# A 3x3 depthwise convolution in seven channel tiles: the seventh tile's taps done by VectorE in a pair with the sixth, instead of by ScalarE and GpSimd

## The chip, the cores and the metric

The kernel runs on one core of one Trainium2 chip. The metric is the device time of one execution in microseconds (us). The engines that matter are TensorE (PE in the profile, with its weight loads as PEld), VectorE (DVE), ScalarE (ACT), GpSimd (POOL) and SyncE (SP), which issues the DMAs. The engines run on their own and meet at semaphores.

## The reference

Two layers, each with a residual, work on `x` of shape (4, 384, 64, 64). Layer 0 is attention over 4096 positions. Layer 1 is a state-space block, and the change lies in it: a projection of the group-normed input, a 3x3 depthwise convolution over 896 channels, SiLU, and a chunked scan.

```python
zxbcdt = useq @ in_proj_w.T
z = zxbcdt[..., :D_INNER]                         # 768 channels
xBC = zxbcdt[..., D_INNER:D_INNER + CONV_DIM]     # 768 + 64 + 64 channels
dt = jax.nn.softplus(zxbcdt[..., D_INNER + CONV_DIM:] + dt_bias)
xBC = jax.lax.conv_general_dilated(xBC, kern, (1, 1), 'SAME', ..., feature_group_count=CONV_DIM) + conv_b
xBC = jax.nn.silu(xBC).reshape(B, L, CONV_DIM)
...
y = _chunk_scan(x, dt, A, Bm, Cm) + D[None, None, :, None] * x
mu = jnp.mean(y, axis=-1, keepdims=True)
var = jnp.var(y, axis=-1, keepdims=True)
y = (y - mu) / jnp.sqrt(var + EPS) * norm_w + norm_b
y = y * z
out = y @ out_proj_w.T
```

## The kernel before, in words

The four samples run one after the other. For each, layer 0 runs first; layer 1 then goes over the 4096 positions in 8 blocks of 512 positions (8 image rows). Channels lie on the 128 partitions, so the 896 convolved channels are 7 tiles. `ORDER` puts the tile with B and C first, so place j = 0 is that tile and places j = 1 to 6 are the six x tiles.

The convolution of a block is made one block ahead, in pieces between the other work of the block before it. For each tile ScalarE copies the projection out of PSUM into `pre` (line 766) and writes the centre tap with the bias into `acc` (line 770). The 8 other taps are added one by one. For places 0 to 5 VectorE does it, with one instruction for a tap: `scalar_tensor_tensor`, acc = pre * weight + acc, on 128x512 (line 1224). The list `CONV` says in which order: places 0 and 1 take turns, places 2 and 3 take turns, then place 4 alone, then place 5 alone. A tap waits for the one before it on the same tile (`step.join`); where two tiles take turns it waits for the last but one, so that two may overlap. For place 6 ScalarE writes the product of a tap into one of two buffers (`conv_act`, line 781) and GpSimd adds it into `acc` (`conv_pool`, line 963), 8 times.

A block is eight units (four chunks of 128 positions, two halves of the heads) and then a norm, gate and output part. Each engine's program is written out by hand in its order. On VectorE unit u is `unit_a_dve` (lines 1290, 1295), `unit_b_dve` of the unit before (lines 1306, 1313) and then the taps from `CONV_AT[u]` to `CONV_AT[u+1]` of the next block. After the units come the step-size chain (lines 1244 to 1276), taps, the reciprocal (line 1352) and scaling (line 1357), taps, the gate (line 1365), and then three groups of taps with the three residual additions (line 1371) between and behind them. On TensorE the end of a block is the output projection (line 607) in 36 instructions, 12 for each residual addition. It goes on at once with the next block's small matmuls (lines 506 to 531), where line 528 waits for the first exponential of ScalarE (line 700), and then with the scan matmuls (546 to 555) and the next projections (line 482). On ScalarE the start of a block is the SiLU of the places 1 to 6 (line 759), each waiting for its tile's last tap, then two copies, the load of the exponential's table, and the exponentials. On GpSimd the block begins with `carry_pool` (line 972), which moves the two lowest rows of `pre`, and ends with `diag_pool` (line 950) and `conv_pool`.

The first block of a sample has a prologue, in which all its taps are done in one go. The eighth block of a sample has no next block, so no taps run in it.

Of the kernel before, what the change touches and what calls it, by code (L numbers as in the profile page):

```python
# [16 lines left out]
ALU = mybir.AluOpType  # L17
ACT = mybir.ActivationFunctionType
AX = mybir.AxisListType

B, C, H, W = 4, 384, 64, 64
# [3 lines left out]
TB = 512  # L25
NB = L // TB
ROWS = TB // W
# [8 lines left out]
XT_ = (DI + 2 * NS) // P  # L36
DIN = 2 * DI + 2 * NS
CH = 128
NC = TB // CH
HP = NT // 2  # L40
NU = 2 * NC
# [11 lines left out]
ORDER = (XT_ - 1, *range(XT_ - 1))  # L53

TAPS = (0, 1, 2, 3, 5, 6, 7, 8)
CONV = [(j, k) for js in ((0, 1), (2, 3), (4,), (5,)) for k in range(len(TAPS)) for j in js]
VT = XT_ - 1


V_BN1, V_LN, V_BN2, V_CW, V_CB, V_NW, V_NB, V_D, V_DTB, V_AL = 0, 12, 14, 26, 89, 96, 102, 108, 114, 115  # L60
# [50 lines left out]
ONE = 1  # L111
# [19 lines left out]
def program(nc, x, vecs, wqkv, wproj, win, wdt, wout, consts, constb, out):  # L131
    ctx = ExitStack()
    with ctx:
# [14 lines left out]
        vec = sb("vec", [P, NV])  # L148
# [34 lines left out]
        def shaped(v, *dims):  # L183
            names = "abcd"[:len(dims)]
            return v.rearrange(f"p ({' '.join(names)}) -> p {' '.join(names)}", **dict(zip(names, dims)))
# [23 lines left out]
        pre = shaped(take(XT_ * (ROWS + 2) * WP), XT_, ROWS + 2, WP)  # L209
        acc = shaped(take(XT_ * TB), XT_, TB)  # L210
        xbc = shaped(take(XT_ * TB), XT_, TB)
        y_sb = shaped(take(NT * TB), NT, TB)
        both = take(4 * HP * CH * 2)
# [8 lines left out]
        sum3 = shaped(both_x, HP, TB)  # L222

        tap_prod = [both[:, n:n + TB] for n in (2 * HP * CH, 6 * HP * CH)]
        c_dup = take(TB)
# [22 lines left out]
        beta_mm beta_ready w_scaled row0_mm row0_done row0_carried top_clear bottom_clear state_clear  # L248
        pj_mm pj_read0 pj_read1 centre_done conv_done tap_ready tap_added silu_done carried bc_dup
        small_mm small_copied xt_mm xdt_ready e_mm exp_done xw_ready cd_ready sdec_ready att_ready  # L250
# [4 lines left out]
        s = {n: sem(n) for n in names}  # L255
# [5 lines left out]
        def own(eng):  # L261

            eng.sem_inc(s["waited"], 1)
# [413 lines left out]
        def block_act(act, b, i, nxt, step):  # L677
# [60 lines left out]
            for half in range(2):  # L738
# [4 lines left out]
                if nxt:  # L743
                    t = 5 + half
                    take_pre(act, b, i, G + 1, t, item(f"a{t}", nxt), nxt)
            if nxt:
                conv_act(act, G + 1)

        def silu(act, G, j):
            if j == 0:  # L750
                act.wait_ge(s["small_mm"], ONE + NC * G)
            if j == 1:
                act.wait_ge(s["gated"], ONE + NT * G)
            if j < VT:
                act.wait_ge(s["conv_done"], ONE + VT * G + j + 1)
            else:
                act.wait_ge(s["tap_added"], ONE + len(TAPS) * (G + 1))
            t = ORDER[j]
            nc.scalar.activation(xbc[:, t, :], acc[:, t, :], ACT.Silu).then_inc(s["silu_done"], 1)

        def take_pre(act, b, i, G1, j, at0, rows):
# [10 lines left out]
                                 scale=vec[:, V_CW + 9 * t + 4:V_CW + 9 * t + 5]).then_inc(s["centre_done"], 1)  # L772

        def conv_act(act, G1):

            t = ORDER[VT]
            act.wait_ge(s["sum2_ready"], ONE + G1)
            for k, tap in enumerate(TAPS):
                dy, dx = tap // 3, tap % 3
                act.wait_ge(s["tap_added"], ONE + len(TAPS) * G1 + max(k - 1, 0))  # L780
                nc.scalar.activation(shaped(tap_prod[k % 2], ROWS, W), pre[:, t, dy:dy + ROWS, dx:dx + W],  # L781
                                     ACT.Identity, scale=vec[:, V_CW + 9 * t + tap:V_CW + 9 * t + tap + 1])\
                    .then_inc(s["tap_ready"], 1)

# [55 lines left out]
        def _(act):  # L840
# [9 lines left out]
            with act.Fori(0, B) as b:  # L850
# [69 lines left out]
                for t in range(XT_):  # L920
                    take_pre(act, b, -1, b * NB, t, PER + 2 + t, ROWS)
                conv_act(act, b * NB)
                silu(act, b * NB, 0)
# [30 lines left out]

        def conv_pool(pool, G1):

            t = ORDER[VT]
            pool.wait_ge(s["centre_done"], ONE + XT_ * (G1 + 1))
            for k in range(len(TAPS)):
                pool.wait_ge(s["tap_ready"], ONE + len(TAPS) * G1 + k + 1)  # L960
                if k:
                    pool.wait_ge(s["tap_added"], ONE + len(TAPS) * G1 + k)
                nc.gpsimd.tensor_tensor(acc[:, t, :], acc[:, t, :], tap_prod[k % 2], ALU.add)\  # L963
                    .then_inc(s["tap_added"], 1)

        def carry_pool(pool, G1):

            pool.wait_ge(s["conv_done"], ONE + G1 * VT)
            own(pool)
            pool.wait_ge(s["tap_ready"], ONE + len(TAPS) * G1)  # L970
            own(pool)
            nc.gpsimd.tensor_copy(pre[:, :, 0:2, :], pre[:, :, ROWS:ROWS + 2, :]).then_inc(s["carried"], 1)

        def block_pool(pool, b, i, nxt, step):
# [59 lines left out]
            if nxt:  # L1034
                diag_pool(pool, G + 1, 0, NC)
                conv_pool(pool, G + 1)

# [4 lines left out]
        def _(pool):  # L1042
# [3 lines left out]
            with pool.Fori(0, B) as b:  # L1046
# [24 lines left out]
                diag_pool(pool, b * NB, 0, NC)  # L1071
                conv_pool(pool, b * NB)
                with pool.Fori(0, NB - 2) as i:
# [139 lines left out]
        def conv_dve(dve, G1, lo, hi, step):  # L1213

            for j, k in CONV[lo:hi]:
                t, last, alone = ORDER[j], k == len(TAPS) - 1, j >= 4
                if k == 0:
                    dve.wait_ge(s["centre_done"], ONE + XT_ * G1 + j + 1)
                else:

                    step.join(0 if alone or (last and j % 2 == 1) else 1)
                dy, dx = TAPS[k] // 3, TAPS[k] % 3
                a = shaped(acc[:, t, :], ROWS, W)
                ins = V.scalar_tensor_tensor(a, pre[:, t, dy:dy + ROWS, dx:dx + W],  # L1224
                                             vec[:, V_CW + 9 * t + TAPS[k]:V_CW + 9 * t + TAPS[k] + 1], a, ALU.mult,
                                             ALU.add)
                if last:
                    ins.then_inc(s["conv_done"], 1)
                else:
                    step(ins)  # L1230
# [86 lines left out]

        CONV_AT = [0, 0, 0, 4, 8, 12, 16, 20, 25]
        DT_AT = 4

        def block_dve(dve, b, i, nxt, step):
# [25 lines left out]
            if nxt:  # L1347
                dt_end(dve, G + 1, step)
                conv_dve(dve, G + 1, CONV_AT[NU], 32, step)
            at0 = item("m2", nxt)  # L1350
# [8 lines left out]
            if nxt:  # L1359
                conv_dve(dve, G + 1, 32, 34, step)  # L1360
            for t in range(NT):
# [13 lines left out]
            if nxt:  # L1375
                conv_dve(dve, G + 1, 34, 40, step)
                residual(0)
                conv_dve(dve, G + 1, 40, 44, step)
                residual(1)
                conv_dve(dve, G + 1, 44, len(CONV), step)  # L1380
                residual(2)
            else:
                for m in range(CT):
                    residual(m)

        QKV_STEPS = 6
        ATT_FIRST, ATT_STEPS, ATT_LAST = 3, 6, 6
        BLK_STEPS = 7 * VT + DT_STEPS
        V_GN0 = 24 + GN_STEPS
# [157 lines left out]
```

## Time and profile before

| | |
|---|---|
| three runs | 6720.56, 6720.56 and 6724.87 us, median 6720.56 |
| span of the profiled execution | 6720.8 us |
| PE, DVE, ACT, POOL busy | 79%, 72%, 40%, 37% of the span |
| instructions of line 1224 | 1536, 1721.7 us busy together |
| instructions of line 963 | 256, 387.4 us busy together |

The span of the profiled execution is its own time to within what the profile shows, and 0.2 us from the median. Line numbers are those of the kernel before. Times in rows of the timeline are in us from the start of the span. A timeline row gives start, length, engine, line, operation, tiles and count, and in brackets how long the engine was idle before it and what ended that.

### The profile page before, as it was taken

What the parts mean: (1) busy time and instruction counts of PE and PEld (TensorE: products, weight loads), DVE (VectorE), ACT (ScalarE), POOL (GpSimd) and SP (SyncE); (2) the same over time, 40 slices, a digit from 0 to 9 for tenths busy, and PEclk for the clock granted to TensorE, in tenths of its full rate; (3) what the DMA queues carried; (4) which work ended last, traced back from release to release, by engine and by line L of the source; (5) the groups of instructions that cost most, each with busy time, mean ns of one, the idle gap of its engine ahead of it and who ended that gap; (6) DMA issues with size and microseconds to landing.
All of it is one profiled execution on the core that took longest, in us unless ns stands there. A gap on an engine that the chain in (4) does not pass through costs nothing.

```text
span 6720.8 us, 71653 instructions
## 1 busy us (share of the span) xinstructions
PE 5292.5 (79%) x18392; PEld 2469.6 (37%) x18392; DVE 4816.8 (72%) x6149; ACT 2685.2 (40%) x4314; POOL 2454.9 (37%) x2136
## 2 busy tenths in 40 slices
PE   4998687777599868777759987877875997787787
PEld 1334343343133434334313343433431344343343
DVE  6553888877655488887765548888876554889887
ACT  3444343443244434344324443434432444333443
POOL 0002455555000245555500024555550002455554
PEclk8998788888699878888869987888886998888888
DMA  1000000000100000000010000000001000000000
GB/s 70 0 0 0 8 6 8 8 10 7 58 0 0 0 8 6 8 9 8 7 58 0 0 0 8 6 8 11 6 9 57 0 0 2 7 6 8 11 7 12
DMA packets 22401, 73.92 MB, mean 11 GB/s; under 512 B 3056, under 2 KB 3280, under 8 KB 20048
## 3 DMA queue, kind: packets, MB, share of 16 engines
q1 hardware_dynamic: 22224, 71.89, 2.9%
q8 instruction: 70, 1.15, 0.1%
q14 instruction: 107, 0.88, 0.0%
HBM read 38.33 MB, written 25.17 MB: 9 GB/s over the span
## 4 chain that ended last, share of the span: by engine, by line
PE 45%; DVE 30%; issue 16%; ACT 4%; POOL 2%; DMA 1%; DVEq 1%; ACTq 0%; SPq 0%; POOLq 0%
PE ps L445 13%; DVE arena L1224 10%; PE ps L607 4%; PE ps L418 4%; PE ps L482 4%; PE ps L392 4%; PE ps L429 3%; PE ps L546 2%; PE ps L549 2%; DVE arena L1244 2%; DVE arena L1148 2%; DVE arena L1342 1%; DVE arena L1306 1%; DVE arena L1352 1%; DVE arena L1313 1%
## 5 line engine op out<-in xcount | busy, mean ns | idle before, releaser
L1224 DVE SCALAR_TENSOR_TENSOR arena<-arena,vec 128x512 f32<-128x512 f32 x1536 | 1721.7, 1162 | 32.3 <-DVE x_sample L1371 12.9
L445 PE MATMUL ps<-arena 128*97 128x512 f32 x2048 | 1056.4, 599 | 31.2 <-ACT arena L882 31.2
L1157 DVE TENSOR_REDUCE maxes<-ps 128x1 f32<-128x512 f32 x1024 | 674.3, 687 | 433.9 <-PE ps L392 426.5
L882 ACT ACTIVATE arena<-ps 128x512 f32<-128x512 f32 x1024 | 607.0, 596 | 830.9 <-PE ps L429 828.8
L1059 POOL TENSOR_TENSOR x_sample<-x_sample,arena 128x512 f32 x96 | 121.6, 1267 | 2100.8 <-ACT arena L873 2100.8
L607 PE MATMUL ps<-arena,w_out 128*128 128x512 f32 x1152 | 568.4, 657 | 291.9 <-DVE arena L1365 291.9
L482 PE MATMUL ps<-x_sample,w_in 128*128 (+2 forms) x1344 | 631.6, 617 | 30.6 <-ACT arena L714 30.6
L583 PE MATMUL ps<-x_sample,w_in 128*128 (+1 forms) x1152 | 622.0, 691 | 7.6 <-DVEq L1346 7.6
L963 POOL TENSOR_TENSOR arena<-arena 128x512 f32<-128x512 f32 x256 | 387.4, 1513 | 447.5 <-ACT arena L781 415.0
L1003 POOL TENSOR_TENSOR arena<-arena 128x384 f32<-128x384 f32 x256 | 329.1, 1286 | 432.8 <-ACT arena L700 432.8
L607 PEld LDWEIGHTS ps<-arena,w_out 128*128 128x128 f32 x1152 | 241.6, 213 | 618.4 <-DVE arena L1365 352.7
L445 PEld LDWEIGHTS ps<-arena 128*97 128x97 f32 x2048 | 326.3, 165 | 350.5 <-ACT arena L882 146.4
L392 PE MATMUL ps<-arena 96*128 96x512 bf16 x1024 | 416.7, 408 | 42.5 <-SPq L268 30.7
L700 ACT ACTIVATE arena<-ps 128x384 f32<-128x384 f32 x768 | 351.5, 488 | 203.2 <-PE ps L531 110.4
L546 PE MATMUL ps<-arena 128*128 128x128 f32 x1536 | 403.1, 348 | 37.0 <-DVE arena L1306 26.0
L429 PE MATMUL ps<-arena 99*128 (+1 forms) x1024 | 386.5, 383 | 12.7 <-DVE arena L1177 12.7
L766 ACT ACTIVATE arena<-ps,beta 128x512 f32<-128x512 f32 (+1 forms) x224 | 151.6, 677 | 595.7 <-PE ps L482 589.8
L482 PEld LDWEIGHTS ps<-x_sample,w_in 128*128 128x128 f32 x1344 | 257.4, 199 | 359.2 <-issue 305.4
L583 PEld LDWEIGHTS ps<-x_sample,w_in 128*128 128x128 f32 x1152 | 254.0, 227 | 359.5 <-issue 328.8
L549 PE MATMUL ps<-arena 128*64 128x128 f32 x3072 | 376.1, 327 | 0.0
L1290 DVE TENSOR_TENSOR arena<-ps,arena 128x384 f32<-128x384 f32 x256 | 142.7, 557 | 293.6 <-ACT arena L689 234.2
L1306 DVE SCALAR_TENSOR_TENSOR arena<-arena,vec,ps 128x128 f32<-128x128 f32 x768 | 220.3, 341 | 177.5 <-PE ps L549 175.8
(172 smaller groups left out, 8614.4 us busy)
## 6 DMA issues: line engine op xcount, KB each, us to landing
x_sample<-x SPq DMA_DIRECT2D x12, 2048.0 KB, 13.5
out<-x_sample SPq DMA_DIRECT2D x96, 256.0 KB, 2.0
w_in<-win SPq DMA_DIRECT2D x4, 2496.0 KB, 22.8
arena<-arena SPq DMA_DIRECT2D x64, 128.0 KB, 2.3
w_out<-wout SPq DMA_DIRECT2D x1, 1152.0 KB, 8.3
w_proj<-wproj SPq DMA_DIRECT2D x1, 576.0 KB, 5.1
kf<-consts SPq DMA_DIRECT2D x1, 486.5 KB, 3.7
kb<-constb SPq DMA_DIRECT2D x1, 352.0 KB, 4.1
```

The source lines that it names most:

```text
L392: nc.tensor.matmul(ps[:, 2 + n % 2, :], q_st[0:QR, bass.ds(nq * TB + mt * P, P)], k_st[0:QR, kc * TB:(kc + 1) * TB], start=True, stop=True ...
L429: nc.tensor.matmul(ps[:, st % 2, :], k_st[0:KS, st * P:(st + 1) * P], q_st[0:KS, bass.ds(qb * TB, TB)], start=True, stop=True).then_inc(s[ ...
L445: mm = nc.tensor.matmul(ps[0:97, bass.ds(out_bank(qb), 1), :].rearrange("p a n -> p (a n)"), v_t[:, st - 1, :], p_sb[:, (st - 1) % 4, :], ...
L482: mm = nc.tensor.matmul(ps[:, at0 % 2, 0:n], w_in[:, k, DI + t * P:DI + (t + 1) * P], xs_[:, k, bass.ds(start, n)], start=(k == 0), stop=( ...
L546: nc.tensor.matmul(y, state[:, HP * hf + t, :], c_dec[:, d, t, :], start=True, stop=False, skip_group_check=True)
L549: mm = nc.tensor.matmul(y[64 * par:64 * par + 64, :], x_dt[:, d, t, par, :], att[:, d, par, t, :], start=False, stop=(par == 1), skip_grou ...
L583: mm = nc.tensor.matmul(ps[:, at0 % 2, :], w_in[:, k, t * P:(t + 1) * P], xs_[:, k, bass.ds(i * TB, TB)], start=(k == 0), stop=(k == CT - 1))
L607: mm = nc.tensor.matmul(ps[:, at0 % 2, :], w_out[:, t, m * P:(m + 1) * P], y_sb[:, t, :], start=(t == 0), stop=(t == NT - 1))
L882: nc.scalar.activation(p_sb[:, st % 4, :], ps[:, st % 2, :], ACT.Exp, scale=QK ** -0.5).then_inc(s["exps"], 1)
L963: nc.gpsimd.tensor_tensor(acc[:, t, :], acc[:, t, :], tap_prod[k % 2], ALU.add)\
L1157: V.tensor_reduce(maxes[:, n // NB, n % NB:n % NB + 1], ps[:, 2 + n % 2, :], AX.X, ALU.max)\
L1224: ins = V.scalar_tensor_tensor(a, pre[:, t, dy:dy + ROWS, dx:dx + W], vec[:, V_CW + 9 * t + TAPS[k]:V_CW + 9 * t + TAPS[k] + 1], a, ALU.mu ...
```

## The change

VectorE does the 8 taps of place 6 too, taking turns with place 5. The ScalarE products, the GpSimd sums, their two semaphores and the two product buffers are gone. The list of taps grows from 48 to 56, and the cut points move: before, the units 2 to 7 took 4, 4, 4, 4, 4 and 5 taps, and now 4, 5, 5, 5, 6 and 6. Behind the step-size chain there are 7 taps before and now; ahead of the gate 2 and 2; behind it, around the residual additions, 6 + 4 + 4 before and 6 + 6 + 4 now.

```diff
-CONV = [(j, k) for js in ((0, 1), (2, 3), (4,), (5,)) for k in range(len(TAPS)) for j in js]
-VT = XT_ - 1
+CONV = [(j, k) for js in ((0, 1), (2, 3), (4,), (5, 6)) for k in range(len(TAPS)) for j in js]
...
-            if nxt:
-                conv_act(act, G + 1)
...
-            if j < VT:
-                act.wait_ge(s["conv_done"], ONE + VT * G + j + 1)
-            else:
-                act.wait_ge(s["tap_added"], ONE + len(TAPS) * (G + 1))
+            act.wait_ge(s["conv_done"], ONE + XT_ * G + j + 1)
...
-                conv_pool(pool, G + 1)
...
-            pool.wait_ge(s["conv_done"], ONE + G1 * VT)
-            own(pool)
-            pool.wait_ge(s["tap_ready"], ONE + len(TAPS) * G1)
+            pool.wait_ge(s["conv_done"], ONE + G1 * XT_)
...
-                t, last, alone = ORDER[j], k == len(TAPS) - 1, j >= 4
+                t, last, alone = ORDER[j], k == len(TAPS) - 1, j == 4
...
-                    step.join(0 if alone or (last and j % 2 == 1) else 1)
+                    step.join(0 if alone or (last and j in (1, 3, 6)) else 1)
...
-        CONV_AT = [0, 0, 0, 4, 8, 12, 16, 20, 25]
+        CONV_AT = [0, 0, 0, 4, 9, 14, 19, 25, 31]
...
-                conv_dve(dve, G + 1, 34, 40, step)
+                conv_dve(dve, G + 1, 40, 46, step)
                 residual(0)
-                conv_dve(dve, G + 1, 40, 44, step)
+                conv_dve(dve, G + 1, 46, 52, step)
                 residual(1)
-                conv_dve(dve, G + 1, 44, len(CONV), step)
+                conv_dve(dve, G + 1, 52, len(CONV), step)
                 residual(2)
```

GpSimd at the end of a block, before: the four products of `diag_pool` (950), then the first of the eight sums, each waiting for ScalarE's product (`tap_ready`) and for the sum before it.

```order
L950 TENSOR_TENSOR arena<-arena,kb 92x6x128 [waits e_mm]
L950 TENSOR_TENSOR arena<-arena,kb 92x6x128 x3
L958 ISA
L960 REGISTER_ALU [waits centre_done]
L963 TENSOR_TENSOR arena<-arena 128x512 [waits tap_ready]
L960 REGISTER_ALU
L963 TENSOR_TENSOR arena<-arena 128x512 [waits tap_added,tap_ready]
```

The same place of the change (line numbers are the changed kernel's; 930 is what 950 was, 939 what 972 was): GpSimd goes from the four products to the loop's branch and then to the carry of the next block, where it waits for the taps.

```order
L930 TENSOR_TENSOR arena<-arena,kb 92x6x128 [waits e_mm]
L930 TENSOR_TENSOR arena<-arena,kb 92x6x128 x3
L1038 REGISTER_ALU
L1038 COMPARE_AND_BRANCH
L937 ISA
L939 COPY arena<-arena 128x7x132 [waits conv_done]
```

So all 8 sums have left GpSimd's queue, and nothing has come in their place. The next two show VectorE between the first two residual additions; before, it is the first four taps of place 5, each behind the one before.

```order
L1371 TENSOR_TENSOR x_sample<-ps,x_sample 128x512
L1372 ISA
L1218 REGISTER_ALU [waits out_read]
L1224 SCALAR_TENSOR_TENSOR arena<-arena,vec 128x512 [waits centre_done]
L128 REGISTER_ALU
L1224 SCALAR_TENSOR_TENSOR arena<-arena,vec 128x512 [waits steps_v]
L128 REGISTER_ALU
L1224 SCALAR_TENSOR_TENSOR arena<-arena,vec 128x512 [waits steps_v]
L128 REGISTER_ALU
L1224 SCALAR_TENSOR_TENSOR arena<-arena,vec 128x512 [waits steps_v]
```

The same place of the change, where 1189 is what 1224 was: six taps, of the places 5 and 6 in turn.

```order
L127 REGISTER_ALU [waits out_read]
L1189 SCALAR_TENSOR_TENSOR arena<-arena,vec 128x512 [waits steps_v]
L127 REGISTER_ALU
L1189 SCALAR_TENSOR_TENSOR arena<-arena,vec 128x512 [waits steps_v]
L127 REGISTER_ALU
L1189 SCALAR_TENSOR_TENSOR arena<-arena,vec 128x512 [waits steps_v]
L127 REGISTER_ALU
L1189 SCALAR_TENSOR_TENSOR arena<-arena,vec 128x512 [waits steps_v]
L127 REGISTER_ALU
L1189 SCALAR_TENSOR_TENSOR arena<-arena,vec 128x512 [waits steps_v]
L127 REGISTER_ALU
L1189 SCALAR_TENSOR_TENSOR arena<-arena,vec 128x512 [waits steps_v]
```

Two taps more stand here, and the wait for the centre taps of the places 5 and 6 has moved ahead of the first residual addition.

## Rows read from the trace of the kernel before

**Rows 1.** The page: busy time by engine, and the chain that ended last.

```profile
PE 5292.5 (79%) x18392; PEld 2469.6 (37%) x18392; DVE 4816.8 (72%) x6149; ACT 2685.2 (40%) x4314; POOL 2454.9 (37%) x2136
...
PE 45%; DVE 30%; issue 16%; ACT 4%; POOL 2%; DMA 1%; DVEq 1%; ACTq 0%; SPq 0%; POOLq 0%
```

**Rows 2.** Windows: stretch, length, busy PE, PEld, DVE, ACT, POOL, then clock, DMA.

```profile
2614.30:2744.00 129.70, 101.80 (x386) 50.64 (x386) 110.83 (x136) 52.62 (x86) 73.08 (x63) 0.86 0.02 8
...
2803.80:2843.90 40.10, 32.30 (x141) 16.47 (x139) 39.59 (x53) 10.55 (x17) 27.02 (x28) 0.83 0.00 0
```

**Rows 3.** Timeline of DVE, taps behind the gate of one block.

```profile
2746.88 8.23 DVE L1224 SCALAR_TENSOR_TENSOR arena<-arena,vec 128x512 f32<-128x512 f32 x6
...
2755.95 5.87 DVE L1224 SCALAR_TENSOR_TENSOR arena<-arena,vec 128x512 f32<-128x512 f32 x4 [0.24 <-DVE x_sample L1371]
...
2762.65 3.11 DVE L1224 SCALAR_TENSOR_TENSOR arena<-arena,vec 128x512 f32<-128x512 f32 x4 [0.23 <-DVE x_sample L1371]
```

**Rows 4.** Line 1224 in four stretches: ns least/median/most, first and last start.

```profile
L1224 DVE SCALAR_TENSOR_TENSOR arena<-arena,vec x17: 736/736/737, 2354.0 to 2364.6; 128x512 f32<-128x512 f32 x17
...
L1224 DVE SCALAR_TENSOR_TENSOR arena<-arena,vec x15: 746/752/753, 2368.0 to 2378.9; 128x512 f32<-128x512 f32 x15
...
L1224 DVE SCALAR_TENSOR_TENSOR arena<-arena,vec x4: 1636/1639/1642, 2748.4 to 2753.5; 128x512 f32<-128x512 f32 x4
...
L1224 DVE SCALAR_TENSOR_TENSOR arena<-arena,vec x4: 937/942/1426, 2804.6 to 2807.6; 128x512 f32<-128x512 f32 x4
```

**Rows 5.** Timeline of POOL behind the gate, and line 1059 in the attention part.

```profile
2748.15 13.12 POOL L963 TENSOR_TENSOR arena<-arena 128x512 f32<-128x512 f32 x8 [14.84 <-ACT arena L781]
2766.09 0.95 POOL L972 COPY arena<-arena 128x924 f32<-128x924 f32 x1 [4.82 <-DVE arena L1224]
...
L1059 POOL TENSOR_TENSOR x_sample<-x_sample,arena x96: 1260/1267/1274, 242.5 to 5637.0; 128x512 f32 x96
```

**Rows 6.** Timeline of ACT at the start of the next block.

```profile
2765.79 1.15 ACT L759 ACTIVATE arena<-arena 128x512 f32<-128x512 f32 x2 [3.62 <-DVE arena L1224]
2766.85 0.18 ACT L688 COPY arena<-ps 128x48 f32<-128x48 f32 x1
```

**Rows 7.** Timeline of PE over the same boundary between two blocks.

```profile
2744.01 17.70 PE L607 MATMUL ps<-arena,w_out 128*128 128x512 f32 x36 [9.75 <-DVE arena L1365]
...
2762.12 0.41 PE L510 MATMUL ps<-kf,arena 12*128 12x12 f32 x4
...
2769.11 0.50 PE L528 MATMUL ps<-arena,kb 92*128 92x384 bf16 x1 [5.49 <-ACT arena L700]
...
2776.30 6.62 PE L482 MATMUL ps<-x_sample,w_in 128*128 x12
```

**Rows 8.** Timeline of PE in the first block of the sample.

```profile
2382.99 0.50 PE L528 MATMUL ps<-arena,kb 92*128 92x384 bf16 x1 [14.01 <-ACT arena L700]
...
2388.49 5.42 PE L482 MATMUL ps<-x_sample,w_in 128*128 x12
```

**Rows 9.** Windows, PE alone: stretch, length, PE busy, granted clock, DMA.

```profile
2769.10:2775.90 6.80, 6.79 (x31) 0.50 0.00 0
...
2806.00:2809.40 3.40, 2.38 (x17) 1.00 0.00 0
2816.30:2819.20 2.90, 0.83 (x5) 1.00 0.00 0
```

**Rows 10.** Timeline of DVE in the units and behind the step-size chain.

```profile
2800.74 0.96 DVE L1295 TENSOR_TENSOR arena<-arena 128x768 f32<-128x768 f32 x1 [0.19 <-ACT arena L700]
2803.03 0.86 DVE L1306 SCALAR_TENSOR_TENSOR arena<-arena,vec,ps 128x128 f32<-128x128 f32 x3 [1.34 <-PE ps L549]
...
2826.66 7.42 DVE L1224 SCALAR_TENSOR_TENSOR arena<-arena,vec 128x512 f32<-128x512 f32 x5
```

**Rows 11.** Timeline of DVE in the prologue of the sample.

```profile
2332.23 47.42 DVE L1224 SCALAR_TENSOR_TENSOR arena<-arena,vec 128x512 f32<-128x512 f32 x48
```

**Rows 12.** Windows, line 607 alone: stretch, length, PE busy, clock, DMA.

```profile
2744.00:2756.30 12.30, 12.29 (x24) 0.84 0.00 0
```

More of the change, by code:

```diff
@@ L222, in program @@
         sum3 = shaped(both_x, HP, TB)
-        tap_prod = [both[:, n:n + TB] for n in (2 * HP * CH, 6 * HP * CH)]
         c_dup = take(TB)
@@ L248, in program @@
         beta_mm beta_ready w_scaled row0_mm row0_done row0_carried top_clear bottom_clear state_clear
-        pj_mm pj_read0 pj_read1 centre_done conv_done tap_ready tap_added silu_done carried bc_dup
+        pj_mm pj_read0 pj_read1 centre_done conv_done silu_done carried bc_dup
         small_mm small_copied xt_mm xdt_ready e_mm exp_done xw_ready cd_ready sdec_ready att_ready
@@ L772, in take_pre @@
                                  scale=vec[:, V_CW + 9 * t + 4:V_CW + 9 * t + 5]).then_inc(s["centre_done"], 1)
[L774 to L783, printed above, removed]
         def take_dt(act, b, i, G1, h, at0):
@@ L921, in _ @@
                     take_pre(act, b, -1, b * NB, t, PER + 2 + t, ROWS)
-                conv_act(act, b * NB)
                 silu(act, b * NB, 0)
@@ L953, in diag_pool @@
                     .then_inc(s["diag_ready"], 1)
[L955 to L964, printed above, removed]
         def carry_pool(pool, G1):
-            pool.wait_ge(s["conv_done"], ONE + G1 * VT)
-            own(pool)
-            pool.wait_ge(s["tap_ready"], ONE + len(TAPS) * G1)
+            pool.wait_ge(s["conv_done"], ONE + G1 * XT_)
             own(pool)
@@ L1071, in _ @@
                 diag_pool(pool, b * NB, 0, NC)
-                conv_pool(pool, b * NB)
                 with pool.Fori(0, NB - 2) as i:
@@ L1348, in block_dve @@
                 dt_end(dve, G + 1, step)
-                conv_dve(dve, G + 1, CONV_AT[NU], 32, step)
+                conv_dve(dve, G + 1, CONV_AT[NU], 38, step)
             at0 = item("m2", nxt)
@@ L1359, in block_dve @@
             if nxt:
-                conv_dve(dve, G + 1, 32, 34, step)
+                conv_dve(dve, G + 1, 38, 40, step)
             for t in range(NT):
@@ L1387, in program @@
         ATT_FIRST, ATT_STEPS, ATT_LAST = 3, 6, 6
-        BLK_STEPS = 7 * VT + DT_STEPS
+        BLK_STEPS = 7 * XT_ + DT_STEPS
         V_GN0 = 24 + GN_STEPS
```

## The prediction

> **What bounds the kernel now.** I read the page's busy line and its chain first [rows 1]: TensorE is busiest, and the chain that ended last is 45% TensorE and 30% VectorE, so the bound changes hands. The change touches only layer 1, so I cut one block of it into windows. The seven blocks of a sample that carry taps for a next block repeat every 129.70 us [rows 2]; four samples make 28 of them. In the second half of the units, 2803.8 to 2843.9, VectorE is busy 39.59 of 40.10 us [rows 2]: there every instruction added to it is added to the block. At the end of a block the timeline shows another order of things. TensorE ends the output projection at 2761.71 (2744.01 + 17.70) and the small matmuls of the next block at 2762.53, and then line 528 starts only at 2769.11, after 5.49 us idle [rows 7]. It waits for ScalarE, whose last two SiLUs start at 2765.79 after waiting for VectorE's last taps [rows 6], which end at 2762.65 + 3.11 = 2765.76 [rows 3]. So the taps behind the gate set the start of the next block.
>
> **Why those taps are slow.** Alone, taps of two tiles in turn follow each other every (2364.6 - 2354.0) / 16 = 0.66 us, and taps of one tile every (2378.9 - 2368.0) / 14 = 0.78 us [rows 4]. Behind the gate, while GpSimd makes its eight sums from 2748.15 to 2761.27 [rows 5], they take 1.64 us each and follow every (2753.5 - 2748.4) / 3 = 1.70 us, by finer starts 1.67 [rows 4]. The four after 2762.65, with GpSimd idle, take 3.11 us together, 0.78 each [rows 3]. The two engines take turns: a sum beside it costs a tap 1.67 - 0.66 = 1.0 us. Here a rule can be weighed. The Trainium skill (SBUF — State Buffer, Who interferes with whom) says that a VectorE instruction with two SBUF inputs contends with a GpSimd instruction that reads SBUF, and speaks of an exclusive lock for the whole instruction. A sum alone takes 1.27 us (line 1059, same shape) [rows 5]; by the rule eight would cost VectorE 10.1 us a block, by the row 8.0. The trace agrees on who collides, not on the full length.
>
> **The end of a block.** Removed are eight sums, eight products and 8 x 1.0 = 8.0 us of stalls. VectorE leaves the gate at 2746.88 [rows 3] with 16 taps instead of 14, all in turn. I follow it. Six taps end near 2746.9 + 6 x 0.66 = 2750.9. The first residual addition needs the first third of line 607. Two thirds (24 of 36) end by about 2756.6 (24 have started by 2756.3 [rows 12], one every 0.43 us), the first third about 12 x 0.43 = 5.2 us sooner, 2751.4. The addition with its gap takes 0.9: 2752.3. Six taps: 2756.3. The second addition, from 2756.6: 2757.5. Four taps, the last 0.75 long: 2757.5 + 3 x 0.66 + 0.75 = 2760.2, against 2765.76 before. The last SiLU then ends before 2761, and ScalarE's next copy waits for the small matmuls, 2762.53. From that copy to line 528 it took 2769.11 - 2766.85 = 2.26 [rows 6, 7]. So line 528 starts at 2762.6 + 2.26 = 2764.85: **-4.26 us** a block. TensorE now sets this stretch, hence a few tenths more or less on the taps do not show. If the taps went at 0.78 they would end at 2762.0 and the start would be near 2765.5, still -3.6.
>
> **The clock behind it.** Behind the 5.49 us idle TensorE runs at a granted clock of 0.50, 1.2 GHz, from 2769.1 to 2775.9 [rows 9]. From line 528 to the end of the two projections (2776.30 + 6.62 = 2782.92) it takes 13.81 us [rows 7]. In the first block of the sample, where the clock rose during it, the same rows take 2388.49 + 5.42 - 2382.99 = 10.92 [rows 8]. That stretch is TensorE's. With the change the idle is 2764.85 - 2763.6 = 1.25 us. Does the clock then stay at 2.4 GHz? Two stretches of the same small matmuls bound it: with 2.38 us busy of 3.40 it stayed; with 0.83 busy of 2.90 it fell behind the stretch [rows 9]. The new place has some 60 to 65% busy, nearer to the first. I take what the first block shows, 13.81 - 10.92 = **-2.9 us**. The ends are 0 (it falls as now) and -3.6 (no slow part at all: in the first block some 0.7 us of the loss remains).
>
> **The units.** Six taps are added: one in the units 3, 4, 5 and 7, two in unit 6. The one of unit 3 is free: before the next state update VectorE idles 0.19 and 1.34 us [rows 10], and the tap takes 0.66 to 0.86. The other five lie in the full stretch. Alone one is worth 0.66; beside the 128-column sums of GpSimd (2804.6 to 2807.6, three steps in 3.0, finer 0.86 from the second on) 0.86 [rows 4]. In unit 7 taps run at 7.42 / 5 = 1.48 because GpSimd's three step-size instructions stand beside them [rows 10], but GpSimd has a fixed amount of work there, and a tap more falls behind it. I take 3 x 0.66 + 2 x 0.86 = **+3.7 us**, ends 5 x 0.66 = 3.3 and 5 x 0.86 = 4.3. Here a rule speaks against the change. The Trainium skill (Perfetto Trace Analysis, Optimizing Scalar/DVE Operations) says that with DVE saturated it may make sense to give work to Scalar or GpSimd, the reverse of this edit; it adds that sharing between GpSimd and DVE may not help because of the read port. By its first half the edit costs time, the slower rival below; by its second half it need not.
>
> **Smaller parts.** Of the seven taps behind the step-size chain six are now of one tile: where GpSimd is not beside them 0.12 more each, one or two such: **+0.15**. The products on ScalarE are hidden before and free now. The carry (line 972) starts earlier and delays nobody. The prologue: 48 taps in 47.42 us [rows 11]. Eight sums less give -8.0; 16 taps in turn at 0.66 in place of 8 at 0.78 give +4.3: **-3.7** a sample, and the path to line 528 hangs on these taps.
>
> **Sum.** A block: -4.26 - 2.9 + 3.7 + 0.15 = -3.3. 28 x -3.3 = -93, the prologues 4 x -3.7 = -15, together -108. Against the profiled execution's span of 6720.8, which is the median of the runs shown to 0.2, that makes 6613 us.
>
> **Rivals.** (a) The clock still falls at the boundary, the gain of 2.9 is nil. [...] A block is worth -4.26 + 3.85 = -0.4, the total -11 - 15 = -26: 6695.
> (b) TensorE, which now sets the end of the block, pays for its own slow start. The 36 matmuls begin at 1.2 GHz; if the clock rises some 3.5 us later than now, seen from their start, half of that, 1.75 us, is added to each block: -1.5 x 28 - 15 = 6663. Against it: nothing says the phase must become worse.
> (c) Slower: VectorE is the bound in the units, and the five taps there cost what a tap costs beside a full GpSimd instruction, 1.67. Place: units 4 to 7. A block then is -4.26 + 8.35 + 0.15 = +4.2 without the clock's gain, 28 x 4.2 - 15 = +104: 6825. It decides for slower from 0.93 us a tap without the clock's gain, and from 1.51 with it. Against it: GpSimd's work in a unit does not grow, so an added tap can meet only what others met before.
> (d) The block's length does not move, because what the end gives the units take: only the prologue remains, 6706, hardly over the 0.2% (13 us) that a measurement here can tell.
>
> **How the numbers follow.** Forecast 0.55, (a) 0.20, (b) 0.08, (c) 0.09, (d) 0.08. The forecast's low end is -4.26 - 3.6 + 3.3 + 0.15 = -4.4 a block, 28 x -4.4 - 15 = -138: 6582; its own range is 6580 to 6650. The 80% range reaches to (a): 6578 to 6700, and leaves out (c) and (d), under 2 in 10. Faster by over 0.2% is the forecast, (a), (b) and some of (d), 0.83; within 0.2% part of (d) and a milder (c), 0.08; slower 0.09.
>
> **What the profile of the change would show.** Taps behind the gate at steps of 0.66, ending near 2760 on this block's scale, ahead of the end of line 607. Line 528 waiting about 1.2 us instead of 5.5. The clock at 1.00 from line 528 through the two projections, or else (a). Unit by unit 0.7 to 0.9 us more in the units 4 to 7. Blocks of about 126.4 us. The prologue's 56 taps in 43.7. The prediction is wrong if the clock falls all the same, if taps in the units cost above 1.5, or if another wait stands before line 528.

## The result, and the profile after

| | before | changed kernel |
|---|---|---|
| median of four runs each | 6721.16 us | 6638.16 us (6637.09 to 6656.14) |
| ratio of the runs | 1 | 0.9883, 95% interval 0.9869 to 0.9897 |
| span of the profiled execution | 6720.8 us | 6634.9 us |

The change saves 1.2%. The forecast was 6613, with a range from 6578 to 6700.

The page of the changed kernel, busy time by engine, the chain, and the taps' group:

```profile
PE 5220.4 (79%) x18392; PEld 2429.3 (37%) x18392; DVE 4786.3 (72%) x6405; ACT 2512.8 (38%) x4058; POOL 2080.8 (31%) x1880
...
PE 49%; DVE 30%; issue 13%; ACT 3%; POOL 2%; DMA 1%; DVEq 1%; ACTq 0%; SPq 0%; POOLq 0%
...
L1189 DVE SCALAR_TENSOR_TENSOR arena<-arena,vec 128x512 f32<-128x512 f32 x1792 | 1678.8, 993 | 28.9 <-DVE x_sample L1336 16.4
```

VectorE makes 256 taps more and is busy 30 us less than before [rows 1]: 1792 taps take 1678.8 us, where 1536 took 1721.7. TensorE's share of the chain is up by four points. Line 1189 is what 1224 was, 604 what 607 was, 525 what 528 was, 479 what 482 was, 751 what 759 was.

Timeline of VectorE behind the gate of one block, which answers to [rows 3]:

```profile
2722.38 4.06 DVE L1189 SCALAR_TENSOR_TENSOR arena<-arena,vec 128x512 f32<-128x512 f32 x6
...
2728.02 4.07 DVE L1189 SCALAR_TENSOR_TENSOR arena<-arena,vec 128x512 f32<-128x512 f32 x6 [0.34 <-DVE x_sample L1336]
...
2733.06 2.74 DVE L1189 SCALAR_TENSOR_TENSOR arena<-arena,vec 128x512 f32<-128x512 f32 x4 [0.22 <-DVE x_sample L1336]
2737.30 0.69 DVE L1336 TENSOR_TENSOR x_sample<-ps,x_sample 128x512 f32 x1 [1.50 <-PE ps L604]
```

Six taps take 4.06 us, 0.66 apart. Now it is the third residual addition that waits 1.50 us for TensorE. TensorE over the same boundary, answering to [rows 7]:

```profile
2719.51 17.64 PE L604 MATMUL ps<-arena,w_out 128*128 128x512 f32 x36 [10.00 <-DVE arena L1330]
...
2740.40 0.47 PE L525 MATMUL ps<-arena,kb 92*128 92x384 bf16 x1 [1.35 <-ACT arena L697]
...
2745.99 5.42 PE L479 MATMUL ps<-x_sample,w_in 128*128 x12
```

And ScalarE, answering to [rows 6]:

```profile
2735.17 1.29 ACT L751 ACTIVATE arena<-arena 128x512 f32<-128x512 f32 x2 [8.71 <-DVE arena L1189]
2738.13 0.20 ACT L685 COPY arena<-ps 128x48 f32<-128x48 f32 x1 [1.67 <-PE ps L507]
```

The SiLUs are done at 2736.46, and ScalarE then waits 1.67 us for TensorE's small matmuls. The wait has changed its owner. Line 525 starts 20.89 us after the output projection, against 25.10 before. The windows of TensorE show the granted clock (the first number behind the bracket; 1.00 is 2.4 GHz). The last row is the same stretch one block later:

```profile
2737.10:2740.40 3.30, 1.95 (x15) 1.00 0.21 79
2740.50:2743.80 3.30, 3.30 (x13) 0.50 0.00 0
2744.10:2751.30 7.20, 7.20 (x30) 1.00 0.00 0
...
2867.80:2878.20 10.40, 10.00 (x47) 1.00 0.00 0
```

It does fall to 1.2 GHz behind the 1.35 us idle, but it is back at 2.4 GHz in the third row, before line 479 starts. One block later, behind the same 1.35 us of idle time, it does not fall at all. VectorE in the units, of which unit 6 (second row) and unit 7 carry six taps:

```profile
2778.55 1.11 DVE L1203 TENSOR_SCALAR arena<-arena 92x512 f32<-92x512 f32 x1
...
2790.26 5.74 DVE L1189 SCALAR_TENSOR_TENSOR arena<-arena,vec 128x512 f32<-128x512 f32 x6
...
2799.11 7.77 DVE L1189 SCALAR_TENSOR_TENSOR arena<-arena,vec 128x512 f32<-128x512 f32 x6
```

To account for the whole I cut each of the 24 blocks that end with another tap-carrying block at three starts: the first matmul of the output projection, line 528, and the end of the next block's first two projections (line 482, 12 instructions). The means over the 24, from the starts and ends in the two timelines:

| stretch of a block | before | changed | difference | forecast |
|---|---|---|---|---|
| output projection to line 528 | 25.10 | 20.71 | -4.39 | -4.26 |
| line 528 to the end of two projections | 13.62 | 10.66 | -2.96 | -2.9 |
| from there to the next output projection | 90.67 | 95.07 | +4.40 | +3.85 |
| sum | 129.39 | 126.44 | -2.95 | -3.3 |

The last boundary of each sample goes from 89.7 to 85.7 us: -4.0. The stretch from one sample's last block to the next sample's first output projection, prologue and first units, goes from 809.1 to 809.4. 24 x -2.95 - 4 x 4.0 + 3 x 0.3 = -86, which is the difference of the spans.

### The profile page after: what moved, and what is told of

It reads as the page before. It is cut to its first block, busy times and chain, and to the rows that moved or that the text cites. A ratio compares the mean times of both kernels' runs of the same rounds, so it can differ in the third digit from the quotient of the medians.

```text
span 6634.9 us, 70907 instructions
## 1 busy us (share of the span) xinstructions
PE 5220.4 (79%) x18392; PEld 2429.3 (37%) x18392; DVE 4786.3 (72%) x6405; ACT 2512.8 (38%) x4058; POOL 2080.8 (31%) x1880
## 4 chain that ended last, share of the span: by engine, by line
PE 49%; DVE 30%; issue 13%; ACT 3%; POOL 2%; DMA 1%; DVEq 1%; ACTq 0%; SPq 0%; POOLq 0%
PE ps L442 13%; DVE arena L1189 11%; PE ps L604 8%; PE ps L415 4%; PE ps L389 4%; PE ps L479 3%; PE ps L426 3%; PE ps L543 2%; PE ps L546 2%; DVE arena L1209 2%; DVE arena L1113 2%; DVE arena L1307 1%; DVE arena L1317 1%; DVE arena L1271 1%; PE ps L487 1%
## 5 line engine op out<-in xcount | busy, mean ns | idle before, releaser
L1189 DVE SCALAR_TENSOR_TENSOR arena<-arena,vec 128x512 f32<-128x512 f32 x1792 | 1678.8, 993 | 28.9 <-DVE x_sample L1336 16.4
L479 PE MATMUL ps<-x_sample,w_in 128*128 (+2 forms) x1344 | 603.7, 595 | 31.3 <-ACT arena L711 31.3
L580 PEld LDWEIGHTS ps<-x_sample,w_in 128*128 128x128 f32 x1152 | 247.9, 223 | 353.6 <-issue 320.8
L479 PEld LDWEIGHTS ps<-x_sample,w_in 128*128 128x128 f32 x1344 | 246.1, 190 | 337.6 <-issue 283.0
L546 PE MATMUL ps<-arena 128*64 128x128 f32 x3072 | 362.2, 317 | 0.0
L711 ACT ACTIVATE arena<-ps,beta 128x512 f32<-128x512 f32 x192 | 125.2, 682 | 619.4 <-DVE arena L1271 490.6
L952 POOL TENSOR_TENSOR arena<-arena 128x128 f32<-128x128 f32 x512 | 334.3, 653 | 40.2
L543 PEld LDWEIGHTS ps<-arena 128*128 128x128 f32 x1536 | 254.9, 206 | 211.4 <-issue 147.4
```

The source lines that it names most:

```text
L479: mm = nc.tensor.matmul(ps[:, at0 % 2, 0:n], w_in[:, k, DI + t * P:DI + (t + 1) * P], xs_[:, k, bass.ds(start, n)], start=(k == 0), stop=( ...
L543: nc.tensor.matmul(y, state[:, HP * hf + t, :], c_dec[:, d, t, :], start=True, stop=False, skip_group_check=True)
L546: mm = nc.tensor.matmul(y[64 * par:64 * par + 64, :], x_dt[:, d, t, par, :], att[:, d, par, t, :], start=False, stop=(par == 1), skip_grou ...
L580: mm = nc.tensor.matmul(ps[:, at0 % 2, :], w_in[:, k, t * P:(t + 1) * P], xs_[:, k, bass.ds(i * TB, TB)], start=(k == 0), stop=(k == CT - 1))
```

## The experiments

Spans below are of the profiled executions; times are medians. Each was compared with the kernel before on its own chip, where that took 6724.5 to 6725.5 us, so kernels from different chips are best compared by their ratios. In a diff, `...` stands for code left out.

### Eight sums put back, on data that nobody uses

```diff
+        def spare_sums(pool, G1):
+            pool.wait_ge(s["centre_done"], ONE + XT_ * (G1 + 1))
+            for k in range(len(TAPS)):
+                pool.wait_ge(s["tap_added"], ONE + len(TAPS) * G1 + k)
+                nc.gpsimd.tensor_tensor(spare[0], spare[0], spare[1], ALU.add).then_inc(s["tap_added"], 1)
...
                 diag_pool(pool, G + 1, 0, NC)
+                spare_sums(pool, G + 1)
```

The scratch tiles lie where the product buffers lay, and ScalarE's last SiLU also waits for the last sum, which is then long done.

> The changed kernel with eight GpSimd sums of 128x512 put back at the end of each block and in the prologue, but on scratch data that nothing uses. VectorE keeps all its 56 taps, ScalarE makes no products. Theory (the sums slow the taps because both engines take turns): the taps behind the gate are at about 1.67 us again while the sums run, end some 7 us later, the first exponential's matmul starts about 5.7 us later, the clock falls there again (3 us more until the projections end), and the prologue is 8 us longer: 24 x 8.8 + 4 x 5.7 + 4 x 8 = +266, about 6904 us. Rival (the gain is from ScalarE's products and their waits going away, or from taking turns between two tiles): within 10 us of the changed kernel's 6638.

Measured: 6859.27 us, ratio to the kernel before 1.0204 (1.0189 to 1.022). VectorE behind the gate, then GpSimd, then TensorE at the boundary, in that kernel:

```profile
2662.27 8.10 DVE L1203 SCALAR_TENSOR_TENSOR arena<-arena,vec 128x512 f32<-128x512 f32 x6
...
2671.32 7.09 DVE L1203 SCALAR_TENSOR_TENSOR arena<-arena,vec 128x512 f32<-128x512 f32 x6 [0.34 <-DVE x_sample L1350]
...
2679.24 2.74 DVE L1203 SCALAR_TENSOR_TENSOR arena<-arena,vec 128x512 f32<-128x512 f32 x4 [0.23 <-DVE x_sample L1350]
...
2663.01 13.53 POOL L943 TENSOR_TENSOR arena<-arena 128x512 f32<-128x512 f32 x8 [14.57 <-ACT arena L765]
...
2684.90 0.50 PE L526 MATMUL ps<-arena,kb 92*128 92x384 bf16 x1 [5.91 <-ACT arena L698]
```

The taps are line 1203 here. The two groups of six that took 4.06 and 4.07 us now take 8.10 and 7.09, while GpSimd makes its sums; the last four, behind the sums, are at their 2.74 again. That is 7.06 us for the block shown. In the prologue, where VectorE does nothing but taps beside the sums, 56 taps take 51.6 to 51.8 us instead of 43.57: 8.1 to 8.3 us for eight sums, the 1.0 each of the prediction. Line 526 starts 25.50 us after the projection (2684.90 - 2659.40). Nothing reads the sums' result, so it is only their presence that costs, 221 us in all. The 45 us that are missing from the 266 expected come from the block's end: line 526 came 4.9 us later on the mean (25.57 against 20.71) and not 5.7, and the stretch behind it took 12.15 and not 13.6, because the clock rose sooner than in the kernel before (over that stretch it was 0.66 to 0.67 in 9 of the 24 blocks and 0.77 to 0.81 in the others; before, 0.63 to 0.65 in 23 of 24). The theory stands, the rival (6638) falls.

### The seventh tile's taps left out

```diff
-                conv_act(act, G + 1)
...
-                conv_pool(pool, G + 1)
...
-                act.wait_ge(s["tap_added"], ONE + len(TAPS) * (G + 1))
+                act.wait_ge(s["centre_done"], ONE + XT_ * (G + 1))
```

The same is done in the prologue, and the carry waits for the centre taps.

> The kernel before with the eight outer taps of the seventh tile left out altogether (its centre tap stays), so its output differs. It shows the gain without its price on VectorE. Theory: the block's end becomes as in the changed kernel (25.1 to 20.7 us from the output projection to line 528, 13.6 to 10.7 behind it), the rest of the block keeps its 90.7 us, the prologue is 8 us shorter: 24 x -7.35 - 4 x 4 - 4 x 8 = -225, about 6496 us. Rival (the units are not the price; VectorE's five added taps there cost nothing): no more than 20 us under the changed kernel, 6618 or more.

Measured: 6527.01 us, ratio 0.9706 (0.9692 to 0.9721). The three stretches are 21.16, 10.98 and 90.66 us. The third is that of the kernel before to 0.01: the changed kernel's +4.40 is wholly the price of its added taps and their places. The total is 31 us short of the forecast: the end gave 3.9 and 2.6 us instead of 4.4 and 2.96 (18 us over the 24), and the last boundaries and the prologues gave some 12 us less than put (one of the four last boundaries kept its length, 89.6 us). Why that one did is open.

### Filler matmuls in TensorE's idle time

```diff
+                if u == 0 and par == 2:
+                    for _ in range(30):
+                        nc.tensor.matmul(ps[:, 7, 192:512], kb[:, B_ID:B_ID + P], kb[:, B_BIG:B_BIG + 320],
+                                         start=True, stop=True)
                 pe.wait_ge(s["exp_done"], ONE + 3 * NU * G + (e - 1 if e >= 2 else 0))
```

> The kernel before with 30 matmuls of 128x320 bf16 into unused PSUM columns in TensorE's queue ahead of line 528 of each block, where it idles 5.5 us. Nothing else is earlier or later. Theory (the 2.9 us behind line 528 are the clock): the clock stays at 2.4 GHz, line 528 still starts 25.1 us after the output projection, and the stretch behind it takes 10.4 to 10.9 instead of 13.6 us: 24 x -2.9 = -70, about 6651 us. Rival (that stretch is short in the changed kernel because other engines are ahead there, not because of the clock): no gain, 6721 us or a little more.

Measured: 6645.57 us, ratio 0.9886 (0.9871 to 0.9901). TensorE at a boundary of that kernel:

```profile
2736.95 4.24 PE L526 MATMUL ps<-kb 128*128 128x320 bf16 x30
2742.48 0.34 PE L532 MATMUL ps<-arena,kb 92*128 92x384 bf16 x1 [1.29 <-ACT arena L704]
...
2747.41 5.42 PE L482 MATMUL ps<-x_sample,w_in 128*128 x12
```

Line 532 is as late as ever (25.11 us after the projection), and the stretch behind it takes 10.24 us instead of 13.62. The clock is the whole difference: over that stretch it was granted 1.00 in all 24 blocks here, and 0.63 to 0.65 in 23 of the 24 before.

```profile
2742.40:2752.90 10.50, 9.98 (x44) 1.00 0.00 0
```

Nothing is earlier and nothing is left out, and 3.38 us a block are won. So the 2.96 us of the change are the clock, which it gets as a by-product of the shorter wait. It also shows how much hangs on it: useless matmuls alone win as much as the whole change.

### Other cut points

```diff
-        CONV_AT = [0, 0, 0, 4, 9, 14, 19, 25, 31]
+        CONV_AT = [0, 0, 1, 5, 11, 15, 19, 24, 30]
...
-                conv_dve(dve, G + 1, CONV_AT[NU], 38, step)
+                conv_dve(dve, G + 1, CONV_AT[NU], 37, step)
...
-                conv_dve(dve, G + 1, 38, 40, step)
+                conv_dve(dve, G + 1, 37, 38, step)
...
-                conv_dve(dve, G + 1, 40, 46, step)
+                conv_dve(dve, G + 1, 38, 45, step)
...
-                conv_dve(dve, G + 1, 46, 52, step)
+                conv_dve(dve, G + 1, 45, 52, step)
```

> The changed kernel with other cut points: unit 1 takes 1 tap, the units 2 to 7 take 4, 6, 4, 4, 5 and 6 (4, 5, 5, 5, 6 and 6 before), one less stands ahead of the gate, and 18 instead of 16 behind it. Theory (VectorE is full from unit 4 to the gate, idle before unit 2 and for 0.9 us in unit 3, and behind the gate it has 1.7 us to spare before ScalarE's next copy): three taps leave the full stretch, about 0.75 us each, the block gets some 2.2 us shorter: 28 x -2.2 = -62, about 6576 us. Rival (the slack behind the gate is less than two taps, or the clock takes back what is won): within 10 us of 6638, or slower.

Measured: 6579.96 us, ratio 0.9773 (0.9754 to 0.9792), single runs from 6547.91 to 6589.62. The third stretch is 91.98 us instead of 95.07. Four taps have left it (three in the units and one ahead of the gate; the expectation counted three), 0.77 us each. The first two stretches are longer, 21.21 and 11.09. The stretches are those of the profiled execution, which was the slowest of the five.

### The cut points with eight filler matmuls

> The cut-points kernel with 8 filler matmuls of 128x320 bf16 (0.136 us each) in the idle time ahead of the first exponential's matmul, into PSUM columns that nobody reads. Theory (with 60% of that stretch busy the clock falls in some blocks and not in others, which is what spreads the cut-points kernel's runs over 6548 to 6590 us): all blocks keep the clock, the block's end goes from 21.2 + 11.1 to about 20.5 + 10.35 us, 24 x -1.5 = -36, about 6545 us with a spread of a few us. Rival (the spread is from elsewhere): no change of the median, 6580, and the same spread.

The edit is the filler above with `range(8)`. Measured: 6538.62 us, ratio 0.9723 (0.971 to 0.9737), single runs from 6533.51 to 6539.63. TensorE at a boundary:

```profile
2699.83 1.25 PE L523 MATMUL ps<-kb 128*128 128x320 bf16 x8
2701.35 0.34 PE L529 MATMUL ps<-arena,kb 92*128 92x384 bf16 x1 [0.27 <-ACT arena L701]
```

The stretch behind line 529 is 10.24 us on the mean, that of the filler kernel, and the spread of the runs has shrunk from 42 to 6 us. The mean granted clock of the cut-points kernel's five runs goes the same way: 0.883 in the fastest, 0.878 and 0.879 in the three slowest. So that spread was the clock's. This is the fastest kernel of the study that computes everything, 2.8% under the kernel before and 1.5% under the change.

### Filler ahead of the output projection

Two kernels put 60 filler matmuls behind the wait for the projection's PSUM bank.

```diff
                 pj_wait(pe, b, i, at0)
+                for _ in range(60 if m == 0 and nxt else 0):
+                    nc.tensor.matmul(ps[:, 7, 192:512], kb[:, B_ID:B_ID + P], kb[:, B_BIG:B_BIG + 320],
+                                     start=True, stop=True)
```

> The same with 60 more filler matmuls ahead of the output projection, where TensorE idles 10 us for the gate. Theory (TensorE now sets the block's end, so the slow start of its 36 matmuls counts): they start at 2.4 GHz and take 15.6 to 16 instead of 17.6 us, 28 x -1.75 = -49, about 6496 us. Rival (VectorE's taps behind the gate, 18 here, are as late and take over the end): between 6520 and 6545 us.

> The changed kernel with only the 60 filler matmuls ahead of the output projection. Theory: the same 1.75 us a block, 28 x -1.75 = -49, about 6590 us; in the kernel before these matmuls' slow start was hidden behind the taps. Rival (the start of the output projection is not the bound): 6638 us.

Measured: 6761.59 us with the cut points (ratio 1.0055, 1.0041 to 1.0069) and 6875.84 us on the changed kernel (1.0227, 1.0211 to 1.0243). Both missed, by my edit and not by the theory's first half: the first stretch did fall, to 18.88 us in both, but the third grew by 10 and 9 us. The wait ahead of the filler ends only when ScalarE has emptied the bank, shortly before the gate, so the filler began there and not in the idle time, and held the projection up until it was through:

```profile
2781.48 10.49 PE L602 MATMUL ps<-kb 128*128 128x320 bf16 x60 [9.12 <-ACT arena L761]
2791.81 8.75 PE L607 MATMUL ps<-arena,w_out 128*128 128x512 f32 x20
```

The gate starts at 2781.63 in that block of the second kernel. Three more kernels have it ahead of that wait.

```diff
+                for _ in range(60 if m == 0 and nxt else 0):
+                    nc.tensor.matmul(ps[:, 7, 192:512], kb[:, B_ID:B_ID + P], kb[:, B_BIG:B_BIG + 320],
+                                     start=True, stop=True)
                 pj_wait(pe, b, i, at0)
```

> The changed kernel with the 60 filler matmuls ahead of that wait. Theory: the projection is shorter by 1.8 us, and the 16 taps are just early enough: 28 x -1.8 = -50, about 6588 us. Rival (another wait stands behind it): 6638 us.

> The kernel before with the same 60 filler matmuls at the same place. Theory (in the kernel before the taps behind the gate set the block's end, and the projection's slow start is hidden behind them): no change, within 8 us of 6721. Rival (TensorE set that end before, too): about 50 us less, 6671 us.

> The cut-points kernel with 8 filler matmuls ahead of the first exponential's matmul and 60 ahead of the output projection, these now ahead of the wait for the projection's PSUM bank, so that they run in TensorE's idle 10 us (behind that wait they began only when ScalarE had emptied the bank, and held the projection up). Theory (TensorE sets the block's end once VectorE does not): the projection starts at 2.4 GHz and ends 1.8 us sooner, but the 18 taps behind the gate then end too late for all of it, so 1.1 us a block show: 28 x -1.1 = -31 from 6539, about 6508 us. Rival (the filler still holds something up): 6539 us or more.

Measured: on the changed kernel 6621.95 us (ratio 0.9848, 0.9833 to 0.9863; single runs 6611 to 6627). On the kernel before 6725.99 us (0.9999, 0.999 to 1.0009). With cut points and the eight other fillers 6544.17 us (0.9729, 0.9716 to 0.9742). TensorE in the first of them:

```profile
2695.14 8.31 PE L601 MATMUL ps<-kb 128*128 128x320 bf16 x60
...
2705.30 15.72 PE L607 MATMUL ps<-arena,w_out 128*128 128x512 f32 x36 [1.85 <-DVE arena L1333]
```

The projection takes 15.72 us instead of 17.64 where the clock holds; in the next two blocks it took 17.41 and 17.27. On the mean of the profiled execution, the fastest of the four, the first stretch falls from 20.71 to 19.53, about two thirds of what was expected, and the second grows to 11.01: the projection ran below 2.4 GHz for a part in 8 of the 24 blocks (granted 0.90 or 0.91), and the clock fell behind line 525 in 16. These two take back 23 of the 50 us expected. TensorE in the kernel before with the same filler:

```profile
2743.99 10.57 PE L610 MATMUL ps<-arena,w_out 128*128 128x512 f32 x24 [1.60 <-DVE arena L1368]
2755.80 5.42 PE L610 MATMUL ps<-arena,w_out 128*128 128x512 f32 x12 [1.25 <-DVEq L1376]
```

There, too, the projection starts at 2.4 GHz: its first 24 matmuls take 10.57 us, where they took 12.3 [rows 12]. But then TensorE waits 1.25 us until VectorE's first residual addition, late behind the slow taps, frees a PSUM bank, and line 528 stays at 25.10 us. So the pair tells what was asked: the same filler wins 16 us by the medians and 24 by the ratios in the changed kernel, and nothing in the kernel before. TensorE sets the block's end only since the change. In the kernel with cut points it wins nothing that can be told (0.9729 against 0.9723 without it): its first stretch is 20.25 us, but the second is back at 10.90.

### Without taking turns

```diff
-CONV = [(j, k) for js in ((0, 1), (2, 3), (4,), (5, 6)) for k in range(len(TAPS)) for j in js]
+CONV = [(j, k) for js in ((0, 1), (2, 3), (4,), (5,), (6,)) for k in range(len(TAPS)) for j in js]
...
-                t, last, alone = ORDER[j], k == len(TAPS) - 1, j == 4
+                t, last, alone = ORDER[j], k == len(TAPS) - 1, j >= 4
...
-                    step.join(0 if alone or (last and j in (1, 3, 6)) else 1)
+                    step.join(0 if alone or (last and j in (1, 3)) else 1)
```

> The changed kernel with place 6 behind place 5 instead of in turn with it: each of these 16 taps waits for the one before it. Theory (a tap of one tile at a time costs 0.78 instead of 0.66 us, and there are 1.7 us to spare behind the gate): the taps end about 2 us later, of which 0.3 to 0.4 show, the prologue is 1.9 us longer: 28 x 0.4 + 4 x 1.9 = +19, about 6657 us. Rival (taking turns is what won the time, not the sums' going): 28 x 4 and more, 6740 us.

Measured: 6643.92 us, ratio 0.9881 (0.9866 to 0.9896). That cannot be told from the changed kernel's 0.9883. Its taps behind the gate:

```profile
2722.40 4.68 DVE L1189 SCALAR_TENSOR_TENSOR arena<-arena,vec 128x512 f32<-128x512 f32 x6
...
2733.41 3.11 DVE L1189 SCALAR_TENSOR_TENSOR arena<-arena,vec 128x512 f32<-128x512 f32 x4 [0.23 <-DVE x_sample L1336]
2736.93 0.69 DVE L1336 TENSOR_TENSOR x_sample<-ps,x_sample 128x512 f32 x1 [0.41 <-PE ps L604]
```

They are slower by the 0.12 us each (4.68 against 4.06 for six), but end at 2736.5, 0.7 us later in all, since the first addition had been waiting 0.56 us for TensorE. ScalarE still waits 0.58 us for TensorE's small matmuls, of the 1.67 before:

```profile
2737.76 0.20 ACT L685 COPY arena<-ps 128x48 f32<-128x48 f32 x1 [0.58 <-PE ps L507]
```

The 24 blocks are as long as before (126.40 and 126.44 us). The prologue's 56 taps take 45.33 us instead of 43.57, and the profiled execution, the slowest of the four, has the rest of its 13 us in the first blocks of the samples.

## Why the prediction was right

The mechanism was as forecast, and the total is 25 us above the forecast, inside the range: two terms were mis-sized, both towards too much gain.

**Who sets the block's end.** Right. The taps set it before, TensorE does now. Line 528 came 4.39 us sooner on the mean, 4.26 forecast. The taps ended at 2735.8, 16.3 us after the start of the projection; my walk gave 16.2 (2760.2 - 2744.0). That the sums and not the taps' number made them late is shown by the sums put back (taps from 0.66 to 1.7 us apart), and that two more tiles in turn hardly matter by the kernel without turns.

**The clock.** Its size was right, 2.96 against 2.9, and that it is the clock is shown by the filler on the kernel before. Two things were not as put. I asked whether the clock would stay at 2.4 GHz. It did both: from line 525 to the end of the two projections it was granted 1.00 in 11 of the 24 blocks, 0.84 or 0.85 in 12 and 0.74 in one, and took 10.35, 10.9 to 11.3 and 12.90 us (0.64 less in the sixth boundary of a sample, where the next projections are one image row shorter). My value came from a block in which it had risen early, and that it met the mean of this mixture is luck. And I multiplied it by 28. The stretch that gains is the one with two projections, which the eighth block of a sample does not have; the boundary ahead of it gained 4.0 us, the end alone. The factor should have been 24: 4 x 2.9 = 12 us too much.

**The units.** Mis-sized: +3.7 and +0.15 forecast, +4.40 measured, 28 x 0.55 = 15 us too much gain. The tap of unit 3 was free, as said: the idle times of 0.19 and 1.34 us [rows 10] shrank to nothing and 0.88. For the five others the stretch grew by 0.88 each. On the mean of the 24 blocks the taps of the units 4 to 7 take 4.82, 4.80, 5.69 and 7.77 us, where they took 3.89, 4.09, 3.88 and 7.20: 4.02 more, 0.80 a tap and not 0.74. I had priced three of them as if GpSimd were idle beside them; that held in unit 7 (0.57 more for one tap) and not in unit 6 (1.81 more for two). What I had not put in the sum at all is what stands beside the taps: the second step-size instruction on VectorE (line 1203 of the changed kernel, 1238 before) takes 1.10 or 1.11 us in 23 of the 28 blocks, with GpSimd at work beside it in the block shown, where it took 0.56 everywhere before, and the seven taps behind the step-size chain take 10.49 instead of 10.24, 0.25 and not 0.15.

**The prologue.** The 56 taps take 43.57 us, where the 48 took 47.42 and 43.7 was forecast. The stretch with prologue and first units grew by 0.3 us. With the units at +4.4 that leaves -4.1 for the prologue, -3.7 forecast. (Cut at the first line 525 of a sample, the part before it is 4.5 to 5.1 us shorter and the part behind it 4.9 to 5.1 us longer.)

**Sum.** -108 + 12 + 15 leaves -81; slightly larger gains at the block's end (0.13 x 24 and 0.06 x 24) and in the prologue (4 x 0.4) make it -87, less 1 at the last boundaries, where 4.0 came instead of 4.26: -86 measured.

**The rivals.** (a), the clock falling as before, did not come: behind line 528 it was 0.63 to 0.65 in 23 of 24 blocks before and is nowhere under 0.74 now, though it falls for a part of the stretch in 13 of them. (c), slower by the price in the units, did not come: 0.88 us a tap, under the 0.93 from which it would have decided even without the clock. It was near. (b) was right in its mechanism and wrong in its size: TensorE's slow start now counts, which the filler ahead of the projection shows (16 to 24 us in the changed kernel, none in the kernel before), but it was no worse than before.

## What to carry to other kernels

Work that is moved to an idle engine is not free if it slows the engine that it was taken from: here eight GpSimd sums of 1.3 us cost VectorE 7 to 8 us, more than the eight taps they spared it (5.3 to 6.2 us, at 0.66 to 0.78 each), and they did so where VectorE was waited for. The runs show who slows whom and by how much; what the two engines contend for they do not show. Before a small edit on the path of TensorE, look what the clock does behind the wait: it paid two fifths of what the block's end gained (2.96 of 7.35 us), and thirty useless matmuls in the idle gap took it alone. A gain behind a wait counts only in those repetitions that have the work behind it, so count them one by one.

## What the hardware showed that I had not expected

With the same 1.35 us of idle time ahead of the first exponential's matmul, the clock fell in some blocks and not in others (13 and 11 of the changed kernel's 24). In the cut-points kernel the stretch behind it took anything from 10.35 to 12.90 us, its length following the granted clock over it, 1.00 to 0.74 (from 9.71 in the sixth boundary of a sample), and single runs differed by 42 us; eight matmuls of 0.136 us in the gap brought it to 10.24 on the mean and the runs to within 6 us. The kernel before repeats its blocks every 129.5 to 129.9 us in 19 of the 24 (the sixth of each sample takes 128.5 to 128.8, and one with an early rise of the clock 126.7), with the clock down behind the boundary in all but that one; the changed kernel's blocks lie between 124.3 and 130.2. What decides between them was not tried.
